# Writing out the beginning of a recurrent kernel as far as iteration 6, in a new order on four engines

**Trace summary.** One profiled execution on the slowest core, in us unless ns is written; L12 is line 12 of the kernel. 1 busy time (PEld: TensorE's weight loads), 2 busy tenths in 40 slices (PEclk: granted clock), 3 DMA queues, 4 the chain that ended last, 5 costly groups with the idle time before them and its releaser, 6 DMA issues.

```text
span 271.1 us, 9482 instructions; the slowest of 8 cores (270.1 to 271.1 us)
## 1 busy us (share of the span) xinstructions
PE 258.1 (95%) x2813; PEld 251.4 (93%) x2813; DVE 226.5 (84%) x1099; ACT 161.7 (60%) x663; POOL 191.7 (71%) x482
## 2 busy tenths in 40 slices
PE   7799999999999999999999999999999999999870
PEld 7689889999999999999999999999999999999760
DVE  2999489888899888998999898998987787968876
ACT  1468466656566556666566656566565765554492
POOL 4137857597768877797779876796779876774853
PEclk9999999999999999999999999999999999999996
DMA  6999500000000000000000000000000000000000
GB/s 157 301 342 335 204 1 2 2 1 4 12 1 15 2 0 13 2 12 4 12 0 13 5 1 12 2 12 2 15 1 12 0 13 4 1 12 4 10 11 19
DMA packets 4225, 10.66 MB, mean 39 GB/s; under 512 B 720, under 2 KB 2768, under 8 KB 3280
## 3 DMA queue, kind: packets, MB, share of 16 engines
q1 hardware_dynamic: 4176, 10.07, 11.9%
HBM read 9.02 MB, written 1.05 MB: 37 GB/s over the span
## 4 chain that ended last, share of the span: by engine, by line
PE 85%; issue 4%; DVE 4%; POOL 3%; DMA 2%; ACT 1%; SPq 0%; POOLq 0%; DVEq 0%; ACTq 0%
PE e_bank L1400 27%; PE chain_bank L1365 9%; PE chain_bank L1379 7%; PE t_bank L1278 5%; PE power_bank L1328 5%; PE power_bank L1317 5%; PE factor_bank L1336 5%; PE factor_bank L1342 4%; PE chain_bank L1373 4%; PE eighth_bank L1350 3%; PE gram_bank L1305 3%; PE gram_bank L1306 3%; PE gram_bank L1308 3%; PE power_bank L1322 2%; PE eighth_bank L1356 2%
## 5 line engine op out<-in xcount | busy, mean ns | idle before, releaser
L427 POOL TENSOR_TENSOR pair<-prod 128x256 f32<-128x256 f32 x63 | 45.7, 727 | 31.0 <-DVE prod L918 27.6
L1400 PE MATMUL e_bank<-w_hi,xt_hi 128*128 128x256 f16 x240 | 64.1, 273 | 0.0
L1400 PE MATMUL e_bank<-w_hi,xt_lo 128*128 128x256 f16 x240 | 62.5, 273 | 0.0
L1400 PE MATMUL e_bank<-w_lo,xt_hi 128*128 128x256 f16 x240 | 61.4, 273 | 0.0
L406 POOL TENSOR_TENSOR xt_lo<-xt,xt_hi 128x256 f16<-128x256 f32 x63 | 42.3, 671 | 14.8 <-ACT xt L584 12.8
L578 ACT ACTIVATE xt_hi<-t_bank 128x256 f16<-128x256 f32 x63 | 24.3, 385 | 42.4 <-PE t_bank L1278 42.1
L571 ACT ACTIVATE xs<-x_all,shift,root 128x256 f32<-128x256 f32 x64 | 38.0, 598 | 8.9 <-DVE shift L807 8.2
L1365 PE MATMUL chain_bank<-state_vr,xt 128*128 128x80 f32 x256 | 41.7, 261 | 0.0
L918 DVE TENSOR_TENSOR prod<-e_bank,gate 128x512 f32<-128x512 f32 x59 | 40.2, 682 | 0.2 <-PE e_bank L1400 0.2
L1365 PEld LDWEIGHTS chain_bank<-state_vr,xt 128*128 128x128 f32 x256 | 37.7, 191 | 0.3
L1379 PE MATMUL chain_bank<-err,xs 128*128 128x32 f32 x252 | 35.5, 239 | 0.0
(11 more groups left out here) (168 smaller groups left out, 805.1 us busy)
## 6 DMA issues: line engine op xcount, KB each, us to landing
x_all<-x_rows SPq DMA_DIRECT2D x7, 1024.0 KB, 17.6
out_rows<-z_sum SPq DMA_DIRECT2D x15, 64.0 KB, 1.6
x_all<-x_rows SPq DMA_DIRECT2D x2, 256.0 KB, 4.1
x_all<-x_rows SPq DMA_DIRECT2D x1, 512.0 KB, 6.9
w_raw<-experts SPq DMA_DIRECT2D x1, 512.0 KB, 7.7
bias_state<-small SPq DMA_DIRECT2D x1, 104.5 KB, 4.7
out_rows<-z_sum SPq DMA_DIRECT2D x2, 32.0 KB, 1.6
```

The costliest lines, as they stand in the source:

```text
L427: nc.gpsimd.tensor_tensor(pair[:, j % 3].rearrange("p e c -> p (e c)"), prod[:, j % 3, 0:half].rearrange("p e c -> p (e c)"), prod[:, j % ...
L1400: ins = nc.tensor.matmul(bank[:, own, :], x, w[:, own, :], start=(piece == 0), stop=(piece == PIECES - 1), skip_group_check=True)
```

**Starting point.**

- time, median of 3 runs: 273.61 us (273.35 to 274.33)
- time of the profiled execution: 273.47 us
- span of its slowest core: 271.1 us
- TensorE matmuls busy: 258.1 us, 95%
- VectorE busy: 226.5 us, 84%
- GpSimd busy: 191.7 us, 71%
- ScalarE busy: 161.7 us, 60%
- granted TensorE clock, mean of this core: 0.991

**Task.**

```python
def _L0_attn_ref(x, W0, Wkv, bkv, eta):
    v = jnp.einsum('bsd,ed->bse', x, Wkv[d:, :]) + bkv[d:]
    scale = 2.0 / (b * d)
    def step(W, inp):
        xt, vt = inp
        y = xt @ W.T
        err = y - vt
        gW = scale * (err.T @ xt)
        return (W - eta * gW, y)
    _, ys = jax.lax.scan(step, W0, (xs, vs))      # 1024 steps of 8 rows

# _L0_ffn_ref: softmax of 16 router logits, the top 6 normalised into gate
for e in range(E):
    out = out + x @ expert_w[e] * gate[:, e:e + 1]

xn = _layernorm(x, axis=-1)                       # x is 8 x 1024 x 256
s = _L0_attn_ref(xn, L0_attn_W0, L0_attn_Wkv, L0_attn_bkv, L0_attn_eta)
g = _silu(_L0_ffn_ref(xn, L0_ffn_router_w, L0_ffn_router_b, L0_ffn_expert_w))
x = x + s * g
```

**Modification.**

`FIRST_ITER` goes from 4 to 7, so that iterations 4, 5 and 6 are written out too, and the calls of the beginning stand in a new order on all four engines. In the part before the loop TensorE issues the expert matmuls of chunks 0 and 1 and the first two of chunk 2, in the kernel before those of chunks 0 and 1. The loop bodies stay as they were, without their special cases for the first iteration. The diff, cut to its core:

```diff
--- before.py
+++ after.py
@@ -54,7 +54,7 @@
 SCALAR_GATED = (CHUNKS - 6, CHUNKS - 4, CHUNKS - 3)
 SUM_ITER = [j + GATE_LAG + 1 for j in range(CHUNKS)]
 SILU_ITER = [SUM_ITER[j] + 1 for j in GROUP_END]
-FIRST_ITER = 4
+FIRST_ITER = 7
 LAST_ITER = CHUNKS - 1
 OUT_ITER = [n + 2 for n in SILU_ITER]
 
@@ -489,24 +489,37 @@
...
+            low_weights(0)
+            shift_logits(0)
+            low_weights(1)
             newton_step(3, 2)
             low_part(7)
+            first_factor(6)
+            newton_step(4, 0)
+            first_factor(7)
+            low_part(8)
+            newton_step(4, 1)
+            low_part(9)
+            unscaled_gates(0)
+            low_part(10)
+            first_factor(8)
+            pairs(0)
+            newton_step(4, 2)
+            quarters(0)
             for k in range(FIRST_ITER, LAST_ITER):
                 for g in group_after(k, MARKED):
                     shift_logits(g)
@@ -1058,126 +1099,170 @@
...
             largest_weights()
-            newton_op(2, 0)
+            newton_op(2, 1)
+            statistics(8)
+            second_factor(0)
+            statistics(9)
+            newton_op(2, 2)
+            statistics(10)
+            newton_op(2, 3)
+            statistics(11)
+            third_factor(0)
             masked_gram(2)
-            second_factor(0)
-            statistics(8)
-            statistics(9)
-            newton_op(2, 1)
-            third_factor(0)
-            newton_op(2, 2)
-            masked_gram(3)
-            newton_op(2, 3)
+            newton_op(2, 4)
+            mean_and_variance(8)
+            mean_and_variance(9)
+            mean_and_variance(10)
+            mean_and_variance(11)
+            newton_op(2, 5)
             second_factor(1)
+            scale_op(0)
             fourth_factor(0)
...
+            guesses(3)
             update(0)
+            second_factor(2)
             fourth_factor(1)
-            second_factor(2)
-            mean_and_variance(8)
-            mean_and_variance(9)
-            statistics(10)
+            statistics(12)
+            statistics(13)
             residual(1)
-            mean_and_variance(10)
+            third_factor(2)
             top_logits(1)
-            third_factor(2)
-            statistics(11)
-            statistics(12)
-            mean_and_variance(11)
-            mean_and_variance(12)
-            statistics(13)
-            fourth_factor(2)
-            update(1)
-            guesses(3)
-            masked_gram(4)
-            residual(2)
-            second_factor(3)
-            top_logits(2)
-            mean_and_variance(13)
             statistics(14)
             statistics(15)
+            mean_and_variance(12)
+            mean_and_variance(13)
+            mean_and_variance(14)
+            mean_and_variance(15)
+            statistics(16)
+            masked_gram(4)
+            update(1)
+            second_factor(3)
+            fourth_factor(2)
+            statistics(17)
+            statistics(18)
+            residual(2)
+            statistics(19)
+            top_logits(2)
             third_factor(3)
-            mean_and_variance(14)
+            masked_gram(5)
+            statistics(20)
             update(2)
-            mean_and_variance(15)
+            second_factor(4)
+            guesses(4)
+            residual(3)
             fourth_factor(3)
-            residual(3)
             top_logits(3)
-            masked_gram(5)
-            second_factor(4)
+            masked_gram(6)
+            mark(0)
+            third_factor(4)
+            replace(0)
+            replace(1)
+            replace(2)
+            replace(3)
             update(3)
-            third_factor(4)
+            fourth_factor(4)
+            statistics(21)
+            second_factor(5)
+            residual(4)
+            mean_and_variance(16)
+            top_logits(4)
+            mean_and_variance(17)
+            mean_and_variance(18)
+            choose(0)
+            third_factor(5)
+            both_sums(0)
+            mean_and_variance(19)
+            mean_and_variance(20)
+            mean_and_variance(21)
+            denominator(0)
+            update(4)
+            fourth_factor(5)
+            residual(5)
+            top_logits(5)
+            masked_gram(7)
+            second_factor(6)
+            guarded_divisor(0)
+            gate_factor(0)
+            one_over_denominator(0)
+            update(5)
+            third_factor(6)
+            residual(6)
+            gates(0)
+            top_logits(6)
+            weights_total(0)
+            masked_gram(8)
+            second_factor(7)
+            fourth_factor(6)
+            gate_experts(0)
+            update(6)
+            third_factor(7)
             for k in range(FIRST_ITER, LAST_ITER):
                 routed, finished = group_after(k, CHOSEN), [g for g in range(GROUPS) if SILU_ITER[g] + 1 == k]
                 fresh = [j for j in range(CHUNKS) if STATS_ITER[j] == k]
-                if k == FIRST_ITER:
-                    fourth_factor(k)
-                    residual(k)
                 if chunk(k + SQUARE):
                     masked_gram(k + SQUARE)
                 if chunk(k - 1 + SQUARE):
                     second_factor(k - 1 + SQUARE)
-                if k > FIRST_ITER:
-                    fourth_factor(k - 1 + PROD4)
-                    residual(k)
+                fourth_factor(k - 1 + PROD4)
+                residual(k)
                 for g in group_after(k, MARKED):
...
@@ -1433,128 +1518,166 @@
...
             fourth_power(2)
             gradient_half(0, 0)
             gradient_half(0, 1)
+            fourth_sum(2)
+            transposes(4)
             product12(1)
-            fourth_sum(2)
             squares(3)
             memory_half(1, 0)
+            product4(2)
             memory_half(1, 1)
-            product4(2)
-            transposes(4)
-            fill()
+            fill()
+            transposes(5)
+            turned_squares(3)
+            product8(2)
             errors(1)
-            product8(2)
-            turned_squares(3)
-            fill()
-            fill()
-            fill()
-            transposes(5)
-            gradient_half(1, 0)
-            product12(2)
-            gradient_half(1, 1)
+            fill()
+            fill()
             fourth_power(3)
             gram(4)
+            product12(2)
+            gradient_half(1, 0)
+            gradient_half(1, 1)
+            fourth_sum(3)
+            transposes(6)
+            squares(4)
             memory_half(2, 0)
             memory_half(2, 1)
-            fourth_sum(3)
+            product4(3)
+            gram(5)
+            turned_squares(4)
             experts(0, 0)
+            errors(2)
+            transposes(7)
+            product8(3)
+            fourth_power(4)
+            gradient_half(2, 0)
+            gradient_half(2, 1)
+            fourth_sum(4)
+            gram(6)
+            memory_half(3, 0)
+            memory_half(3, 1)
+            product12(3)
+            squares(5)
+            product4(4)
             experts(0, 1)
-            squares(4)
-            errors(2)
-            product4(3)
             experts(0, 2)
             experts(0, 3)
+            errors(3)
+            product8(4)
+            turned_squares(5)
             experts(0, 4)
-            gradient_half(2, 0)
-            gradient_half(2, 1)
-            product8(3)
-            turned_squares(4)
             experts(0, 5)
-            experts(0, 6)
-            experts(0, 7)
-            memory_half(3, 0)
-            product12(3)
-            memory_half(3, 1)
-            gram(5)
-            fourth_power(4)
-            errors(3)
-            experts(0, 8)
-            experts(0, 9)
-            fourth_sum(4)
-            squares(5)
             gradient_half(3, 0)
             gradient_half(3, 1)
-            transposes(6)
-            product4(4)
-            experts(0, 10)
+            fourth_power(5)
+            product12(4)
+            fourth_sum(5)
+            experts(0, 6)
             memory_half(4, 0)
             memory_half(4, 1)
+            squares(6)
+            experts(0, 7)
+            product4(5)
+            experts(0, 8)
+            errors(4)
+            turned_squares(6)
+            experts(0, 9)
+            product8(5)
+            experts(0, 10)
+            gradient_half(4, 0)
+            gradient_half(4, 1)
+            fourth_power(6)
+            product12(5)
             experts(0, 11)
-            product8(4)
-            turned_squares(5)
             experts(1, 0)
-            transposes(7)
-            product12(4)
             experts(1, 1)
+            memory_half(5, 0)
+            memory_half(5, 1)
             experts(1, 2)
             experts(1, 3)
+            gram(7)
+            errors(5)
+            transposes(8)
+            fourth_sum(6)
             experts(1, 4)
+            squares(7)
```

(217 more changed lines are left out.)

**Estimate beforehand.** The prediction took TensorE to set the pace, below its full rate, with 5.5 us of slack before iteration 7. Of this 3 us would come back: 273.6 - 3.0 = 270.6 us, 268.8 to 272.9 in 8 cases of 10.

**Effect.** Change in run time: -0.62%.

The changed kernel takes 271.52 us in the median of 20 runs, the kernel before 273.57 us in as many; the ratio is 0.9938, with a 95% interval of 0.9918 to 0.9957, that is 0.4 to 0.8% faster. The span of the median core falls from 270.75 to 268.4 us. The part of the gain that the traces place before iteration 7 is 2.2 us: over the eight cores the median start of iteration 7 goes from 43.69 to 41.52 us.

The account below looks back on a forecast made before the run.

Parts of the forecast that it names:

- the slack: Iterations 1 to 7 on TensorE: gaps and fillers of 5.5 us, most of it behind 32.68 us.
- the new spread of the pieces gives back what iterations 4 to 6 lose: TensorE, iterations 4 to 6, almost without pieces: 11.38 us read against 7.95, so 3.4 us lost; the change spreads pieces there.
- 17.4 us would do for the stretch: Iterations 1 to 7: six full iterations, 22.5 us, less 5.1 us for 46 fewer pieces; the kernel before needs 22.91.
- of the slack 3 us come back: Before iteration 7, nearly all in iterations 4 to 6: 3 us of the 5.5 us slack regained.
- VectorE's load would bind: VectorE, 25 to 45 us: 86% busy at a 3 us cut, 97% at 5 us, where in-order waits would bind.
- the start would not move: Beginning of the recurrence: the gain of 3 us was put nearly all in iterations 4 to 6.
- The way to the other side: VectorE, ahead of chunk 0's third factor: four statistics, not two, delay first errors 2 us, leaving 275 us; slower 0.05.
- the shift arrives at the end one for one: Behind iteration 7 TensorE has no gaps, so 3.0 us gained before it shorten the whole time by 3.0 us.

**Why the prediction was right, and where it was off.**

The forecast was 270.6 us, 3.0 us less, within 268.8 to 272.9, and faster by over 0.5% with a chance of 0.80. Measured were 271.52 us, 2.05 us or 0.6% less (0.4 to 0.8). The place of the gain was forecast rightly. That the size came so near is in part luck: the slack was taken for twice what it is, and the share of it that comes back was held down by a limit of VectorE that didn't act.

**The main cause of the gain.** The beginning of the kernel before, from the start of iteration 1 to that of iteration 7 ("the stretch"), took 22.91 us and now takes 20.86. With all the new orders, but the expert matmuls of chunks 0 and 1 ("the pieces") in runs as in the old beginning, it takes 22.17. So the orders bring 0.74 us, and the spreading of the pieces, once the orders are there, brings 1.31. That is the larger part, and it has two sources. TensorE waits briefly, again and again, for results of the other engines; pieces in between fill these waits, some 0.9 us by the starts of the weight loads. And a piece between two fp32 matmuls costs less than one in a run of up to 14; that leaves some 0.4 us.

The spreading brings nothing without the orders. TensorE issues its matmuls in the written order, and in the old one iteration 5 stood behind chunk 8, whose transposes hung on a normalization that waited for GpSimd's last Newton steps. With the old orders and the pieces moved from the first iterations to the iterations 4 to 6, the stretch stayed at 22.92 us: TensorE stood still for 0.91 us ahead of those transposes. With the Newton steps put ahead of the low weights as well, it fell to 22.25. In the changed kernel iteration 5 starts 1.2 us before chunk 8's transposes, where it had started 3.2 us behind them.

**That the new spread of the pieces gives back what iterations 4 to 6 lose.** Half right. The loss was there: the changed kernel needs 10.70 us for them, where 13.81 were needed. (The forecast put 11.38 us against three iterations; that was read from 32.68 us, 2.4 us into iteration 4.) Its cause was in part the one forecast, since TensorE had waits there that pieces could fill, and 24 of them moved there cost nothing. But this alone gained nothing: what they no longer filled ahead of chunk 8 became a wait. The wait for chunk 8 had to go too. The forecast named transposes and Grams brought forward in half a sentence and gave them no term of their own.

**That 17.4 us would do for the stretch, so that 5.5 us are slack.** This is the term that was mis-sized. It took a full iteration of 3.75 us and subtracted 0.11 us for each of 46 absent pieces, a price read from four pieces in a row. Twelve matmuls of that shape, put between the fp32 matmuls of the changed kernel, cost 0.54 us together, 0.045 each. The weight load of an fp32 matmul can begin 0.11 us ahead of it behind a piece, and only 0.03 us behind an fp32 matmul of 32 columns; the same matmul then takes 0.36 us in place of 0.43. At 0.045 us the sum is 22.5 - 46 x 0.045 = 20.4 us, an estimate, since not every slot is alike. It isn't a floor: with one VectorE call moved besides, the stretch was 20.22 us, and no weight load of TensorE started over 0.15 us behind the matmul ahead of it any more. The slack was thus some 2.7 us, and the change took 2.05 of it.

**That of the slack 3 us come back.** 2.05 did. Of the 0.95 us that are missing, 0.64 has a cause of its own (the rest, 0.31, was never there: the slack was smaller than 3 us): one small VectorE operation, 0.17 us elsewhere, took 1.05 while GpSimd ran a subtraction of 1.15 us over SBUF, and iteration 3 grew to 3.73 us. With that VectorE call moved to a quiet place iteration 3 took 3.12 us and the stretch 20.22. The page "SBUF — State Buffer" of the Trainium skill, section "Who interferes with whom", has the two engines lock each other out of a shared port pair for a whole instruction, and counts scalar operations of this kind among those that can take it. The trace agrees: the operation began 0.14 us after the subtraction and ended 0.04 us after it. That the ports are the cause, and not something else that the two engines share, is the page's statement; the runs show that the time goes when the call is moved.

**That VectorE's load would bind.** It didn't. VectorE is busy for 15.75 us of the 20 from 25 to 45 us, 79%, where 86% had been set against a cut of 3 us, and 0.9 of the 15.75 us is the drawn-out operation. What cost time was this collision, not the load.

**That the start would not move.** Right. The way to the other side was that earlier statistics hold back the first errors by 2 us. The first error product starts at 18.88 us, where it had started at 19.36, on the two slowest cores. Iteration 1 starts at 21.23 us there, where it had started at 21.15, and at 20.68 against 20.81 in the median of all cores.

**That the shift arrives at the end one for one.** Right. Behind iteration 7 both kernels take 3.73 to 3.75 us an iteration; iteration 7 starts 2.17 us earlier in the median core, and the time is 2.05 us less.

What stays open: which of the new orders gives how much of the 0.74 us. Three matmuls of the old stretch, chunk 4's transposes (0.21 us from start to start) and one filler (0.11), are no longer in it. The Newton steps gave 0.67 in the old kernel with the pieces moved, but how much they give in the new one wasn't tried. The split of the 1.31 us into waits and cheaper places is read from starts, not from a run that has one without the other. That a piece hides part of an fp32 weight load is shown by the starts of the loads above. The Trainium skill, page "TensorE: Matmul & The Clock Gate", section "Step-by-step: what each phase is for", says that the next weights load while the present matmul runs; the trace agrees, with loads that begin 0.03 to 0.11 us ahead of their matmul, while the one before still runs.

**What to carry to other kernels.**

Price an instruction where it will stand. A matmul in a run and the same matmul between two short fp32 ones differ by more than half (0.11 and 0.045 us here), and one that stands in a wait costs next to nothing. A bound on a stretch worked out with the wrong price promises time that isn't there. Before filler work is moved, look for what sets the dates of the stretch. Filler spread over short waits brings time (1.3 us here), but not as long as an engine that works in order meets another's late result further on: then the wait moves there, and the sum stays the same (22.91 and 22.92 us here). When orders on VectorE and GpSimd are laid out by hand, look for small operations whose time in the trace is that of the other engine's long one; moving one call gave back 0.6 us here.

**What the runs showed that was not expected.**

- In the old order, 24 expert matmuls moved from the first iterations into the iterations 4 to 6 changed the distance from iteration 1 to 7 by 0.01 us (22.91 to 22.92).
- Ten pieces spread over the iterations 5 and 6 cost 0.16 us together, since most of them stand where TensorE would wait, while a run of 14 cost 1.53.
- In the changed kernel a VectorE operation on 128 x 4 elements took 1.05 us in place of 0.17 (1.04 to 1.06 on the eight cores).
- In the kernel before there is a milder case, unnoticed before: the shift of norm group 1, 128 x 2 elements with two inputs in SBUF, took 0.66 us where the same line takes 0.15 to 0.16 elsewhere, beside a GpSimd subtraction of 0.67 us that began 0.02 us before it.

```profile
12.24 0.66 DVE L807 SCALAR_TENSOR_TENSOR shift<-neg_mean,unscaled_rstd 128x2 f32<-128x2 f32 x1
```

```profile
12.22 0.67 POOL L406 TENSOR_TENSOR xt_lo<-xt,xt_hi 128x256 f16<-128x256 f32 x1 [8.62 <-DVE xt_lo L783]
```
